# Attention steps of a transformer layer: the row-tiled products of a step issued as one block

### What is the reference?

```python
def ada_rms(x, t, w, tw):
    n = x * rsqrt(mean(square(x), -1, keepdims=True) + EPS)
    return n * (w * (1.0 + t @ tw.T))[:, None, :]
...
h = ada_rms(x, time_emb, ln1_w, ln1_tw)
q, k, v = h @ Wq.T, h @ Wk.T, h @ Wv.T
q, k = apply_rope(q, pos_ids), apply_rope(k, pos_ids)
scores = einsum('bkgsd,bktd->bkgst', qg, k) / sqrt(HD)
attn = softmax(scores, axis=-1)
ctx = einsum('bkgst,bktd->bkgsd', attn, v)
x = x + ctx @ Wo.T
h = ada_rms(x, time_emb, ln2_w, ln2_tw)
return x + (silu(h @ Wg.T) * (h @ Wu.T)) @ Wd.T
```

### What does the change do?

The scores move to the other half of each of the four banks, and a step's scores and transposed scores are issued together. The maximum of the next batch waits for that whole block, and the exponential waits for that maximum. `values` runs one step after its exponential in every step, on two context banks in turn; the projection and the transposes come behind it, and both output projections of the first half stand together at the end of step 5. On ScalarE the copy of qk_t stands after the exponential. In the prologue the squares of batch 1 move from GpSimd to ScalarE, and some products change places and banks.

```diff
-CUTS_BY_STEP = (0, 1, 1, 1, 1, 1, 0, 0)
+CUTS_BY_STEP = (1, 1, 1, 1, 1, 0, 0, 0)
...
+        def qkv_bank(b):
+            return x_bank[b % 2 if b < 4 else 0]
 
         def ctx_bank(b):
-            return {B - 2: y_bank, B - 1: x_bank[1]}.get(b, v_bank)
+            return x_bank[1] if b % 2 else v_bank
...
             def scores(b):
                 pe.wait_ge(qk_ready, b + 1)
                 if b == 0:
-                    pe.wait_ge(ln1_ready, 3)
-                if b == 1:
-                    pe.wait_ge(top_ready, 1)
+                    pe.wait_ge(ln1_ready, 2)
+                if b >= 1:
+                    pe.wait_ge(top_ready, b)
                 if b >= 2:
                     pe.wait_ge(exp_done, b - 1)
                 for g in range(KT):
                     for j in range(RG):
-                        mm = pe.matmul(r_banks[:, j, g * S:(g + 1) * S], qk_t[row(j), b % 3, g * S:(g + 1) * S],
+                        mm = pe.matmul(r_banks[:, j, QT + g * S:QT + (g + 1) * S], qk_t[row(j), b % 3, g * S:(g + 1) * S],
                                        qk_t[row(j), b % 3, 2 * S:3 * S], start=True, stop=True, tile_position=(HD * j, 0))
...
             def scores_t(b):
-                if b + 1 < B:
-                    pe.wait_ge(top_ready, b + 2)
-                else:
+                if b + 1 == B:
+                    pe.wait_ge(top_ready, B)
                     pe.wait_ge(exp_done, B - 1)
...
             for s in range(B):
                 if s + 1 < B:
                     scores(s + 1)
-                if s + 3 < B:
+                scores_t(s)
+                if s >= 1:
+                    values(s - 1)
+                if s == 0:
+                    project(3)
+                if s + 2 < B:
+                    turn_qk(s + 2)
+                if s == 0:
+                    pe.wait_ge(gain2_ready, KT)
+                    first_squares(3)
+                if 1 <= s and s + 3 < B:
                     project(s + 3)
-                if s == 0:
-                    turn_top(0)
-                if 1 <= s and s + 2 < B:
-                    turn_qk(s + 2)
                 if s == B - 3:
                     pe.wait_ge(ld_w[0], 16)
-                    pe.wait_ge(ctx_ready, HB)
                     pe.wait_ge(turned_ready, 2 * B)
                     pe.wait_ge(v_ready, B)
+                    pe.wait_ge(ctx_ready, HB)
                     out_project(x_bank[0], 0, 0, wo_done)
-                if s == B - 2:
-                    values(s - 2)
-                scores_t(s)
-                if s == 0:
-                    turn_qk(2)
-                    pe.wait_ge(gain2_ready, KT)
-                    first_squares(3)
-                if 1 <= s < B - 3:
-                    values(s - 1)
-                if s == B - 3:
                     out_project(x_bank[1], 0, 1, wo_done)
                 if s == B - 2:
                     sum_squares()
                 if s + 1 < B:
                     turn_top(s + 1)
-            values(B - 3)
-            values(B - 2)
             values(B - 1)
...
             def exps(b):
                 act_e.wait_ge(s2_done, b + 1)
                 if b >= 2:
                     act_e.wait_ge(vl_done, b - 1)
+                if b + 1 < B:
+                    act_e.wait_ge(top_ready, b + 2)
...
             for s in range(B):
-                if s == 0:
-                    take_top(0)
-                if 1 <= s and s + 2 < B:
-                    take_qk(s + 2)
                 if s == B - 2:
                     square_x2(0, 1)
-                    invert_sums(s - 2)
                 if s == B - 1:
                     root2(0)
                 exps(s)
+                if s + 2 < B:
+                    take_qk(s + 2)
                 if s == 0:
-                    take_qk(2)
                     root1(3)
-                if 1 <= s < B - 3:
+                if s >= 1:
                     invert_sums(s - 1)
                 if s == B - 3:
                     square_x2(0, 0)
                 if s + 1 < B:
                     take_top(s + 1)
                 cut_weights(CUTS_BY_STEP[s])
             cut_h2(0)
-            invert_sums(B - 3)
-            invert_sums(B - 2)
             invert_sums(B - 1)
...
             def maxima(b):
                 dve.wait_ge(s1_done, b + 1)
+                if b >= 1:
+                    dve.wait_ge(s2_done, b)
...
-                                 r_banks[:, :, 0:QT].rearrange("p j (g t) -> p j g t", g=KT), AX.X, ALU.max,
+                                 r_banks[:, :, QT:2 * QT].rearrange("p j (g t) -> p j g t", g=KT), AX.X, ALU.max,
                                  negate=True).then_inc(top_ready, 1)
```

More of the change, by code:

```diff
@@ L146, in block_program @@
         tab_step, table_ready, trig_ready = sem("tab_step"), sem("table_ready"), sem("trig_ready")
-        sq_ready, sq1_ready, sqsum_ready, ss_done, ln1_ready, rstd1_ready = sem("sq_ready"), sem("sq1_ready"), sem("sqsum_ready"), sem("ss_done"), sem("ln1_ready"), sem("rstd1_ready")
+        sq_ready, sqsum_ready, ss_done, ln1_ready, rstd1_ready = sem("sq_ready"), sem("sqsum_ready"), sem("ss_done"), sem("ln1_ready"), sem("rstd1_ready")
         turn_ready = sem("turn_ready")
@@ L175, in ss1_cols @@
         def ss1_cols(n):
-            return (r_banks[:, n, :] if n < 3 else v_bank[:, :]).rearrange("p (b t) -> p b t", t=S)
+            if n == 2:
+                return y_bank[:, 3 * S:4 * S].rearrange("p (b t) -> p b t", t=S // 2)
+            return (r_banks[:, n, :] if n < 2 else v_bank[:, :]).rearrange("p (b t) -> p b t", t=S)
+        def qkv_bank(b):
+            return x_bank[b % 2 if b < 4 else 0]
         def ctx_bank(b):
-            return {B - 2: y_bank, B - 1: x_bank[1]}.get(b, v_bank)
+            return x_bank[1] if b % 2 else v_bank
         def gate_chunk(i):
@@ L235, in first_squares @@
                     if n < 2:
-                        pe.wait_ge((sq_ready, sq1_ready)[n], 1)
+                        pe.wait_ge(sq_ready, n + 1)
                     else:
@@ L240, in first_squares @@
                     for k in ks:
-                        mm = pe.matmul(ss1_cols(n)[:, i, :], square[:, k, toks(b)], ones[:, :], start=k == 0, stop=k == ks[-1])
+                        mm = pe.matmul(ss1_cols(n)[:, i, :], square[:, k, toks(b)], ones[:, 0:S // 2 if n == 2 else S],
+                                       start=k == 0, stop=k == ks[-1])
                 mm.then_inc(ss_done, 1)
@@ L249, in project @@
                 if b >= 2:
-                    pe.wait_ge(turned_ready, 2 * (b - 1))
-                    pe.wait_ge(v_ready, b - 1)
+                    last = b - 1 if b > 4 else b - 2
+                    pe.wait_ge(turned_ready, 2 * (last + 1))
+                    pe.wait_ge(v_ready, last + 1)
                 for k in ks:
-                    mm = pe.matmul(x_bank[b % 2][:, 0:QKV], norm[:, k, toks(b)], wqkv_s[:, k, :], start=k == 0, stop=k == KT - 1)
+                    mm = pe.matmul(qkv_bank(b)[:, 0:QKV], norm[:, k, toks(b)], wqkv_s[:, k, :], start=k == 0, stop=k == KT - 1)
                     if k == KT - 1:
@@ L259, in turn_qk @@
                 if b == 1:
-                    pe.wait_ge(qk_ready, 1)
+                    pe.wait_ge(ln1_ready, 3)
                 if b >= 2:
@@ L311, in values @@
                     pe.wait_ge(ln1_ready, len(ss1_batches))
-                elif b == B - 2:
-                    pe.wait_ge(toptr_ready, B)
-                elif b == B - 1:
+                elif b == 1:
+                    pe.wait_ge(turned_ready, 2 * 4)
+                    pe.wait_ge(v_ready, 4)
+                else:
+                    pe.wait_ge(ctx_ready, b - 1)
+                if b == B - 3:
                     pe.wait_ge(x2_ready, KT)
-                else:
-                    pe.wait_ge(ctx_ready, b)
                 for n, w in enumerate((v[:, b, :], ones[:, 0:HD])):
@@ L394, in _ @@
             project(1)
-            first_squares(2)
             pe.wait_ge(gain1_ready, KT)
-            scales(tw2_s, ld_tw2, v_bank, scale2_done, (0,))
+            scales(tw2_s, ld_tw2, v_bank, scale2_done)
             pe.wait_ge(ld_ident, 16)
@@ L400, in _ @@
             project(2, (0,))
+            pe.wait_ge(qk_ready, 1)
+            first_squares(2)
             scores(0)
-            scales(tw2_s, ld_tw2, v_bank, scale2_done, (1,))
+            project(2, (1,))
             turn_qk(1)
-            project(2, (1,))
+            turn_top(0)
             for s in range(B):
@@ L459, in copy, with square_x @@
                 return nc.scalar.activation(dst, src, ACT.Copy)
-            def square_x(p):
-                act_e.wait_ge(ld_x[p + 1 if p else 0], 16)
-                r = toks(2 * p, 2) if p else toks(0)
+            def square_x(n):
+                act_e.wait_ge(ld_x[n], 16)
+                r = toks(n) if n < 2 else toks(2 * n - 2, 2)
                 nc.scalar.activation(square[:, :, r], x[:, :, r], ACT.Square).then_inc(sq_ready, 1)
@@ L544, in _ @@
```

(45 more changed lines are left out.)

### What did one profiled run look like?

One profiled execution on the slowest core, in us unless ns is written; L12 is line 12 of the kernel. 1 busy time (PEld: TensorE's weight loads), 2 busy tenths in 40 slices (PEclk: granted clock), 3 DMA queues, 4 the chain that ended last, 5 costly groups with the idle time before them and its releaser, 6 DMA issues.

```text
span 127.1 us, 2148 instructions
## 1 busy us (share of the span) xinstructions
PE 120.0 (94%) x808; PEld 88.5 (70%) x808; DVE 76.6 (60%) x148; ACT 56.8 (45%) x104; POOL 32.7 (26%) x46
## 2 busy tenths in 40 slices
PE   6979999999989989899999999999999999999990
PEld 6856776667655445585687887877878888878760
DVE  2978995678665333749983955575455552255342
ACT  4488343855782856996083457710121011101100
POOL 1125541055225190019999700000000000000000
PEclk9999999999999999999999999999999999999999
DMA  2899980000000000000000000000210000000004
GB/s 68 229 313 391 391 313 3 0 5 0 0 5 3 0 0 5 0 0 0 0 0 5 0 0 0 0 0 0 110 55 5 0 0 0 0 0 0 3 0 165
DMA packets 5209, 6.57 MB, mean 52 GB/s; under 512 B 720, under 2 KB 3152, under 8 KB 5200
## 3 DMA queue, kind: packets, MB, share of 16 engines
q1 hardware_dynamic: 5056, 6.44, 14.7%
q10 hardware_dynamic: 144, 0.00, 0.1%
HBM read 5.40 MB, written 1.05 MB: 51 GB/s over the span
## 4 chain that ended last, share of the span: by engine, by line
PE 80%; DVE 5%; DMA 4%; ACT 4%; SPq 2%; issue 1%; POOL 1%; DVEq 0%; ACTq 0%; POOLq 0%
PE r_banks L216 12%; PE r_banks L218 12%; PE r_banks L217 12%; PE x_bank L216 6%; PE x_bank L218 6%; PE x_bank L217 6%; PE x_bank L253 4%; PE r_banks L297 4%; DMA x<-in_x_t 4%; PE r_banks L281 3%; PE v_bank L320 3%; DVE top L672 3%; PE x_bank L326 3%; ACT prob L490 2%; PE y_bank L264 2%; PE x_bank L334 2%
## 5 line engine op out<-in xcount | busy, mean ns | idle before, releaser
L216 PE MATMUL r_banks<-h_h,w_h 128*128 128x512 f32 x64 | 25.9, 405 | 0.3 <-DVE h_l L699 0.3
L531 ACT ACTIVATE gate<-r_banks 128x512 f32<-128x512 f32 x16 | 9.4, 597 | 37.1 <-PE r_banks L218 37.1
L218 PE MATMUL r_banks<-h_h,w_l 128*128 128x512 f32 x64 | 25.3, 395 | 0.0
L217 PE MATMUL r_banks<-h_l,w_h 128*128 128x512 f32 x64 | 25.2, 393 | 0.0
L708 DVE TENSOR_TENSOR act<-r_banks,gate 128x512 f32<-128x512 f32 x16 | 11.0, 690 | 21.9 <-PE r_banks L218 16.7
L810 POOL TENSOR_TENSOR w_l<-w_s,w_h 128x512 fp32r<-128x512 f32 x12 | 16.6, 1399 | 24.2 <-ACT w_h L459 24.2
L216 PEld LDWEIGHTS r_banks<-h_h,w_h 128*128 128x128 f32 x64 | 12.0, 188 | 3.7 <-issue 1.0
L712 DVE TENSOR_TENSOR act_l<-act,act_h 128x512 fp32r<-128x512 f32 x16 | 14.0, 873 | 0.5
L218 PEld LDWEIGHTS r_banks<-h_h,w_l 128*128 128x128 f32 x64 | 12.0, 188 | 3.1
L217 PEld LDWEIGHTS r_banks<-h_l,w_h 128*128 128x128 f32 x64 | 12.0, 188 | 3.0 <-issue 0.2
L672 DVE TENSOR_REDUCE top<-r_banks 128x8 f32<-128x1024 f32 x8 | 9.8, 1222 | 5.2 <-PE r_banks L281 4.9
(11 more groups left out here) (108 smaller groups left out, 169.5 us busy)
## 6 DMA issues: line engine op xcount, KB each, us to landing
w_s<-in_weights SPq DMA_DIRECT2D x13, 256.0 KB, 6.4
x<-in_x_t SPq DMA_DIRECT2D x3, 256.0 KB, 5.5
out_t<-x SPq DMA_DIRECT2D x3, 256.0 KB, 2.1
tw_s<-in_tw SPq DMA_DIRECT2D x2, 256.0 KB, 4.1
wqkv_s<-in_wqkv SPq DMA_DIRECT2D x1, 320.0 KB, 5.0
x<-in_x_t SPq DMA_DIRECT2D x2, 128.0 KB, 2.8
out_t<-x SPq DMA_DIRECT2D x2, 128.0 KB, 1.9
ident<-in_consts SPq DMA_DIRECT2D x1, 64.0 KB, 5.0
```

Source lines behind the costliest of these rows:

```text
L216: pe.matmul(dst, wh, xh, start=first, stop=False)
L217: pe.matmul(dst, wh, xl, start=False, stop=False)
L218: return pe.matmul(dst, wl, xh, start=False, stop=last)
L531: nc.scalar.activation(gate[:, n % 2, :], r_banks[:, n % 2, :], ACT.Silu).then_inc(g_free, 1)
```

### What were the times without the change?

| | before |
|---|---|
| device time, median of 3 | 129.01 us |
| the profiled execution: its time, and its span | 129.14 us, 127.1 us |
| busy share of the span: TensorE, VectorE, ScalarE, GpSimd | 94%, 60%, 45%, 26% |
| granted TensorE clock, all slices | 9 (tenths, 90% or more) |
| chain of work that ended last, TensorE's share | 80% |
| exponentials (L490) of batches 0 to 7 start at | 17.86, 22.82, 27.18, 31.53, 35.88, 41.23, 46.14, 50.13 us |
| second residual of the first half (L688) ends at | 43.83 us |
| sum of squares of the second norm (L334) starts at | 46.03 us |

### What was predicted before the run?

It took TensorE's work and a dependency chain as almost equally long in steady steps (4.39 us against 4.35, no gain); the tail's 0.7 + 0.74 - 0.3, about 1.1 us, moved the end to 130.0 us, range 128.7 to 131.2.

### What happened to the run time?

Change in run time: +0.74%.

| | before | after |
|---|---|---|
| device time, median of 5 | 129.01 us (128.91 to 129.26) | 129.94 us (129.63 to 130.37) |
| ratio to before, 95% interval | | 1.0074 (1.0054 to 1.0094) |
| profiled execution: its time, and its span | 129.14 us, 127.1 us | 129.63 us, 127.7 us |
| TensorE busy | 120.0 us (94%) | 117.9 us (92%) |
| chain of waits: TensorE, VectorE, issue | 80%, 5%, 1% | 73%, 11%, 7% |

The kernel is slower by 0.93 us in the median. In the two traces TensorE takes the same time for the MLP, so all of the profiles' difference of 0.6 us arises ahead of the first gate product. Two changes of rate stand out in the first exponentials: the first interval fell from 4.96 to 4.52 us, and each of the next three rose from 4.35 to 4.55. The last three intervals hold the output projections and the sum of squares, at other places than before; together they fell by 0.36 us.

The account below looks back on a forecast made before the run.

Parts of the forecast that it names:

- The total: Whole kernel: 130.0 us, range 128.7 to 131.2; chances: faster 0.25, within 0.2% 0.13, slower 0.62.
- The steady steps gain nothing: Steady steps: a dependency chain of 4.39 us against 4.35 before, exponentials within 0.3 us of their old times.
- the forecast's path: In a steady step, exponential to top product: 2.15 us to the top_t copy, 0.28 for it, 0.1 of handover.
- The tail: Output projections to first gate product: root 0.7 us late, inverted sums 0.74, 0.3 given back; about 1.1 us later.
- The rest at full load: After the first gate product: TensorE at full load with unchanged work, so the end moves as much as that product.
- The way to the other side: Steady steps: fewer tiling switches and an early top_t copy give 4.05 us steps, 128.6 us in all; faster had 0.25.

### Why the forecast time held, and where its steps did not

The main cause of the slower time, by what it gives back when it is taken away, is the new place of one ScalarE copy, that of the transposed q and k (qk_t), behind the exponential. The transpose of the maxima, next on TensorE, waits for it, and the next block of products waits behind that transpose. A steady step, from one exponential to the next, became 4.55 us long where it had been 4.35, though TensorE's own work in it had fallen from 4.35 to 4.12 us. With that copy alone given to VectorE, beside the exponential, a step took 4.01 us and the kernel 127.98 us instead of 129.94; in the kernel before, with nothing but that copy moved behind the exponential, a step took 4.97 us and the kernel 131.03 us. A second, smaller cause is in the tail: ScalarE inverts a batch's softmax sums ahead of the cut of h2 (the second norm's output) that the first gate product needs. With these sums behind that cut, and nothing else changed, the kernel took 129.41 us. With the copy on VectorE and the sums behind the cut it took 126.95 us, 2.06 under the kernel before. In the traces, counted from the first projection product to the first gate product, the copy's new place costs 2.16 us and that of the sums 0.67. So the rest of the change, taken as a whole, is a gain, and these two places in ScalarE's order outweigh it; what the block of row-tiled products is worth without the changes beside it (the prologue, the place of the values, the context banks) was not measured.

- *The total.* Forecast 130.0 us, measured 129.94. This agreement is partly luck: the wait that lengthened the steps was missed, and the loss in the tail was put too high.
- *"The steady steps gain nothing", at 4.39 us a step.* This step failed. The forecast followed the copy of the transposed maxima (top_t), held up by the qk_t copy and the inverted sums in ScalarE's order, to the top product. In the trace that copy was done at 29.34 us and its product started at 29.61, right behind the products ahead of it: it wasn't waiting. That it started 2.57 us behind the exponential, where the forecast's path gives 2.53, is chance. What waited was the transpose of the maxima, with TensorE idle 0.43 us for the qk_t copy. The forecast did not have this wait, though the code states it. The exponentials of batches 1 to 4 still came within 0.33 us of the old times, because the first interval fell by 0.44 us ahead of the three that rose by 0.20 each. In that first step the qk_t copy stood behind the exponential before the change too, so that there the orders are compared with the same wait in both: 4.96 us in the old one and 4.52 in the new one. In the later steps the same comparison gives 4.97 us (the kernel before with that copy moved) and 4.55.
- *The tail.* The mechanism held and the sizes were off. The first output projection came at 40.56 us (forecast 40.2), the second residual ended at 44.89 (forecast 44.6). The sum of squares started only 0.43 us late and its root 0.38, where 0.7 was forecast; the inverted sums cost 0.73 (forecast 0.74); the last exponential waited 0.49 us less behind the root (forecast 0.3). The sum is 0.38 + 0.73 - 0.49 = 0.62 us, and the first gate product came 0.59 us late, not 1.1.
- *The rest at full load.* From the first gate product to TensorE's last product it was 70.96 us before and after, as forecast. The profiled execution of the kernel after was the fastest of its five, and its span is 0.6 us longer than before's; the median is 0.93 us longer. What bears on this gap is the prologue, which the forecast left out. In the six traces with the new prologue the exponential of batch 0 follows the first projection product by 10.53 to 10.56 us, and that product, which in four of them ended its wait with the load of its weights, starts anywhere from 7.42 to 8.00 us (7.44 in the kernel after). In the two traces with the old prologue the chain of waits goes by the load of x instead, and the exponential starts at 17.83 and 17.86 us; with the new one it starts at 17.97 to 18.56. So the trace of the kernel after shows an early start. That its other executions started later is likely, but no trace shows them.
- *The way to the other side*, steps of 4.05 us from fewer changes of TensorE's tilings (full-array products, 128*128 in the trace's lines; row-tiled ones, 32*128; column-tiled ones, 128*32) and an early copy of top_t. The forecast gave it less weight than the loss, and it didn't come about; but shorter steps were within reach. With the qk_t copy on VectorE the mean step was 4.01 us, and the same products that took 4.36 us of TensorE in the old order took 3.93 in one step of the new one. That fewer changes of tiling shorten a step, and the 4.05 us, are the author's estimate; no row of the forecast gives them. In the traces the transposed scores took 0.65 us behind full-array transposes in the kernel before and 0.43 behind other row-tiled products with the copy on VectorE. No run separates the change of tiling from other effects of order.

Why the transpose waits for a copy of other columns at all: both use one PSUM bank, `y_bank`, the transpose of the maxima in columns other than those the copy reads, and the program puts a semaphore between them. No run here shows what happens without that wait; it was kept in all of them.

### What carries over to other kernels?

When the order of a program changes, list every wait of the next instruction on the critical engine, those that only guard a shared bank too, and see where each one's releaser now stands in its own engine's order; here one copy moved behind a 1.02 us exponential and undid a gain of some 0.3 us per step (4.35 us before, 4.01 with the copy out of the way). Busy time and length of a step, read side by side, show such a case: here TensorE's busy time fell from 4.35 to 4.12 us while the step grew from 4.35 to 4.55, so TensorE was waiting, and the idle note of its next instruction named the releaser. In an experiment that moves an instruction forward, check what it will then wait for: the transposes of q and k, moved ahead of the values, waited 0.36 us for VectorE's rotation, and the steps stayed at 4.55 us. Handing the copy to an engine with idle time left TensorE's order as it was (VectorE was busy 3.14 us of the 4.55 before it took the copy, 3.62 of the 4.01 with it; means of three steps).

### What did the runs show of the hardware that was not expected?

The same products of a step took TensorE 4.36 us in one order and 3.93 us in another (4.35 and 3.99 us in the mean of three steps), at a granted clock of 1.00 in both; the two orders also write to different places in PSUM, and no run separates the two. The copy of 128x384 elements out of PSUM took 0.48 us on ScalarE and 0.56 on VectorE, 0.08 us apart, while in the kernel before its place alone made 0.62 us of a step (4.35 us ahead of the exponential, 4.97 behind it).
